# Linear layer inside the wide attention's last iterations, scan in the same block; routing, experts and combination in one block

## What was changed

The linear layer takes pairs of rows, and pairs 0 to 5 run inside iterations 12 to 15 of the wide attention and in its tail; pairs 6 and 7 run in the first steps of the scan. Its inverse roots are cut into single operations that stand between others. The scan joins the block of the two attentions, with PSUM banks shared by name. Its rows are normalised on GpSimd in place of ScalarE, and its gate is one VectorE operation in place of two GpSimd ones. The late weight products of the wide attention are reordered. Routing, experts and combination become one block, and a small Gelu at the end of routing precedes the experts' own. At the start of the wide attention two folds go ahead of the first normalised rows and of the slots' sum of squares.

```diff
+def scale_op(dve, m, stage, first, last, i):
+    cut = slice(first, last)
+    var, veps, rstd, tmp = m.mv[:, cut, 1], m.veps[:, cut], m.rstd[:, cut], m.tmp16[:, cut]
+    if i > 0:
+        dve.wait_ge(m.s_link, m.link_last[stage, first])
+    if i == 0:
+        for b in range(first, last):
+            ins = dve.bn_aggr(m.mv[:, b, :], m.bn[:, b, :])
+    elif i == 1:
+        ins = dve.tensor_scalar(veps, var, EPS, None, ALU.add)
+    elif i == 2:
+        ins = dve.tensor_scalar(rstd.bitcast(I32), veps.bitcast(I32), -0.5, RSQRT_MAGIC, ALU.mult, ALU.add)
+    elif i % 3 == 0:
+        ins = dve.tensor_tensor(tmp, rstd, rstd, ALU.mult)
+    elif i % 3 == 1:
+        ins = dve.scalar_tensor_tensor(out=tmp, in0=tmp, scalar=-0.5, in1=veps, op0=ALU.mult, op1=ALU.mult)
+    else:
+        ins = dve.scalar_tensor_tensor(out=rstd, in0=tmp, scalar=1.5, in1=rstd, op0=ALU.add, op1=ALU.mult)
...
+                if t == LIN0:
+                    late(pe, 0)
+                if t > LIN0:
+                    wait(pe, s.late_kept, 1)
+                    lin.turn(pe, t - LIN0 - 1)
...
+                if t > LIN0:
+                    lin.multiply(pe, t - LIN0 - 1)
...
+            b = B - 1
+            turn(b, 0)
+            late(pe, 2)
+            lin.turn(pe, 3)
+            late(pe, 3)
+            turn(b, 1)
+            lin.multiply(pe, 3)
+            pe.wait_ge(loaded[b % DEEP], 32 * (b // DEEP + 1))
+            pe.wait_ge(s.res, b)
+            mix(b, 0)
+            turn(b, 2)
+            lin.turn(pe, 4)
+            late(pe, 4)
+            late(pe, 5)
+            mix(b, 1)
+            lin.multiply(pe, 4)
+            late(pe, 6)
+            lin.turn(pe, 5)
+            mix(b, 2)
+            late(pe, 7)
+            lin.multiply(pe, 5)
...
+                top(t, 0)
+                if t == 9:
+                    stats_done(dve, m, "wide", 8)
+                if 9 <= t < 13:
+                    scale_ops(dve, m, "lin", 0, 8, 3 * (t - 9), 3 * (t - 8))
+                if t == 13:
+                    stats_done(dve, m, "wide", 12)
+                if 13 <= t:
+                    scale_ops(dve, m, "lin", 8, 12, 4 * (t - 13), 4 * (t - 13) + 2)
+                top(t, 1)
...
+                if t == LIN0:
+                    scale_made(dve, m, "lin", 0)
+                if t >= LIN0:
+                    lin.rows(dve, t - LIN0)
...
+                if t > LIN0:
+                    lin.add(dve, t - LIN0 - 1)
...
+            scale_made(dve, m, "lin", 8)
+            lin.rows(dve, 4)
+            lin.rows(dve, 5)
+            lin.add(dve, 3)
+            stats_done(dve, m, "lin", 8)
+            scale_ops(dve, m, "scan", 0, 8, 0, SCALE_OPS)
+            wait(dve, s.y, B)
+            dve.tensor_tensor(m.x[:, B - 1, :], m.x[:, B - 1, :], Y, ALU.add).then_inc(s.res, 1)
+            wait(dve, s.res, B)
+            row_stats(dve, m, "wide", B - 1)
...
+                if t == LIN0:
+                    keep_late(act, 0)
+                if t > LIN0:
+                    lin.keep(act, t - LIN0 - 1)
...
+                if t >= LIN0:
+                    lin.widen(act, t - LIN0)
+                if t > LIN0:
+                    lin.halve(act, t - LIN0 - 1)
...
+class LinearLayer:
+    def __init__(self, nc, ctx, mem, m, bank):
+        self.m, self.s = m, Sems(nc, ctx, "lin", "x8 xb xt xtc y yc xbias res")
+        sb = lambda n, dt: mem.enter_context(nc.sbuf_tensor(f"lin_{n}", [128, 2, 2, 128], dt))
+        self.x8, self.xb, self.xbT, self.y16 = sb("x8", FP8), sb("xb", BF16), sb("xbT", BF16), sb("y16", F16)
+        self.pXT = bank[:, 0:128].bitcast(BF16).rearrange("p (g c) -> p g c", g=2)
+        self.pY = bank[:, 256:512].rearrange("p (g c) -> p g c", g=2)
+    def rows(self, dve, p):
+        wait(dve, self.s.xb, p - 1)
+        for i in range(2):
+            ins = normalise(dve, self.m, self.x8[:, p % 2, i, :], 2 * p + i, saturate=False)
+        ins.then_inc(self.s.x8, 1)
+    def widen(self, act, p):
+        wait(act, self.s.x8, p + 1)
+        wait(act, self.s.xt, p - 1)
+        act.activation(self.xb[:, p % 2, :, :], self.x8[:, p % 2, :, :], ACT.Copy).then_inc(self.s.xb, 1)
+    def turn(self, pe, p):
+        wait(pe, self.s.xb, p + 1)
+        wait(pe, self.s.yc, p)
+        for i in range(2):
+            ins = pe.transpose(self.pXT[:, i, :], self.xb[:, p % 2, i, :], self.m.ident16[:, :])
+        ins.then_inc(self.s.xt, 1)
+    def keep(self, act, p):
+        wait(act, self.s.xt, p + 1)
+        wait(act, self.s.y, p - 1)
+        act.activation(self.xbT[:, p % 2, :, :], self.pXT, ACT.Copy).then_inc(self.s.xtc, 1)
+    def multiply(self, pe, p):
+        wait(pe, self.s.xtc, p + 1)
+        for i in range(2):
+            ins = pe.matmul(self.pY[:, i, :], self.xbT[:, p % 2, i, :], self.m.ffn_wT[:, :], start=True, stop=True)
+        ins.then_inc(self.s.y, 1)
+    def halve(self, act, p):
+        wait(act, self.s.y, p + 1)
+        wait(act, self.s.res, p - 1)
+        act.activation(self.y16[:, p % 2, :, :], self.pY, ACT.Copy).then_inc(self.s.yc, 1)
+    def bias(self, pool, p):
+        rows = self.m.x[:, 2 * p:2 * p + 2, :]
+        wait(pool, self.s.x8, p + 1)
+        pool.tensor_tensor(rows, rows, self.m.ffn_bias[:, :].unsqueeze(1).broadcast_to([128, 2, 128]), ALU.add).then_inc(self.s.xbias, 1)
+    def add(self, dve, p):
+        rows = self.m.x[:, 2 * p:2 * p + 2, :]
+        wait(dve, self.s.yc, p + 1)
+        wait(dve, self.s.xbias, p + 1)
+        dve.tensor_tensor(rows, rows, self.y16[:, p % 2, :, :], ALU.add).then_inc(self.s.res, 1)
+        wait(dve, self.s.res, p + 1)
+        for i in range(2):
+            row_stats(dve, self.m, "lin", 2 * p + i)
+def scan(nc, ctx, m, lin, before):
+    s = Sems(nc, ctx, "scan", "xn xt xtc pr thd thg th inp a h ht res")
+    G = 2
+    NS = B // G
+    with ExitStack() as tmp:
         sb = lambda n, sh, dt=F32: tmp.enter_context(nc.sbuf_tensor(f"ls_{n}", sh, dt))
...
         xn, xnT = sb("xn", [128, 2, G, 128]), sb("xnT", [128, 2, G, 128])
         th = sb("th", [128, 2, 3, G, 128])
         inp, a, h = sb("inp", [128, 2, G, 128]), sb("a", [128, 2, G, 128]), sb("h", [128, 2, G, 128])
...
+        pair = lambda bank, i: m.bank[bank][:, 256 * i:256 * i + 256].rearrange("p (g c) -> p g c", g=G)
+        pX = [pair(1, 0), pair(2, 0)]
+        pG = [(pair(3, 0), pair(3, 1), pair(0, 0)), (pair(4, 0), pair(4, 1), pair(6, 0))]
+        pH = pair(7, 0)
...
+            pe.wait_ge(before.ex, 3 * B)
+            turn_rows(0)
+            pe.wait_ge(before.ptc, 3 * B)
+            pe.wait_ge(before.late_kept, 8)
+            project(0)
+            turn_rows(1)
+            project(1)
+            pe.wait_ge(before.res, B)
+            lin.turn(pe, 6)
+            turn_rows(2)
+            lin.multiply(pe, 6)
+            turn_states(0)
+            project(2)
+            lin.turn(pe, 7)
+            turn_rows(3)
+            lin.multiply(pe, 7)
+            turn_states(1)
+            project(3)
+            for k in range(4, NS + 2):
+                turn_rows(k)
+                turn_states(k - 2)
+                project(k)
...
+            keep_rows(0)
+            keep_rows(1)
+            bend(0)
+            lin.widen(act, 6)
+            lin.widen(act, 7)
+            lin.keep(act, 6)
+            keep_rows(2)
+            lin.halve(act, 6)
+            bend(1)
+            lin.keep(act, 7)
+            keep_rows(3)
+            lin.halve(act, 7)
+            bend(2)
+            for k in range(3, NS):
+                keep_rows(k + 1)
+                bend(k)
...
+                    wait(pool, s.xt, k - 1)
                     for i in range(G):
...
+                        b = G * k + i
+                        ins = pool.tensor_scalar(xn[:, k % 2, i, :], m.x[:, b, :], m.mv[:, b, 0:1], m.rstd[:, b:b + 1],
+                                                 ALU.subtract, ALU.mult)
+                    ins.then_inc(s.xn, 1)
...
+            rows(0)
+            rows(1)
+            decay(0)
+            lin.bias(pool, 6)
+            lin.bias(pool, 7)
+            for k in range(2, NS + 1):
+                rows(k)
+                decay(k - 1)
...
+            def gate(k):
+                if inside(k, NS):
+                    wait(dve, s.th, k + 1)
+                    wait(dve, s.h, k - 1)
+                    dve.scalar_tensor_tensor(out=inp[:, k % 2, :, :], in0=th[:, k % 2, 0, :, :], scalar=1.0, in1=th[:, k % 2, 1, :, :],
+                                             op0=ALU.add, op1=ALU.mult).then_inc(s.inp, 1)
...
+            stats_done(dve, m, "wide", B)
+            scale_ops(dve, m, "lin", B - 4, B, 0, 3)
+            lin.add(dve, 4)
+            scale_ops(dve, m, "lin", B - 4, B, 3, 7)
+            lin.add(dve, 5)
+            scale_ops(dve, m, "lin", B - 4, B, 7, SCALE_OPS)
+            scale_made(dve, m, "lin", B - 4)
+            lin.rows(dve, 6)
+            lin.rows(dve, 7)
+            stats_done(dve, m, "lin", B - 4)
```

(180 more changed lines are left out.)

341 lines of the change are left out of this document (117 added, 224 removed).

## What the kernel has to compute

```python
# two decoder layers on x (16, 128, 128); per layer: x += attn(norm x); x += cross_attn(norm x, ctx); x += ffn(norm x)
# layer 0: self attention, 16 heads of 8; cross attention, 16 heads of 64 ("wide"); linear layer in e4m3
def _L0_ffn_ref(x, weight, bias):
    x_mat = quantize_e4m3(x2d, SCALE).astype(jnp.float16)
    w_mat = quantize_e4m3(weight, SCALE).astype(jnp.float16)
    return (x_mat @ w_mat.T).astype(jnp.float32) + bias
# layer 1: scan; cross attention, 16 heads of 8; mixture of experts with soft routing (8 experts, 64 slots)
def _L1_attn_ref(x, Wg, bg, Wv, bv, Wd, bd):
    g, v, d = x @ Wg + bg, x @ Wv + bv, x @ Wd + bd
    x_scan = jax.nn.sigmoid(g) * jnp.tanh(v)
    a = 0.001 + 0.998 * jax.nn.sigmoid(d)
    return _linear_scan(x_scan, a)      # h[s] = a[s] * h[s - 1] + x_scan[s]
```

## Where the time went without the edit

| | us |
|---|---|
| median of 3 runs | 719.42 (717.43 to 722.28) |
| the profiled execution, its time | 719.09 |
| its span, first to last instruction | 717.3 |
| PE (TensorE) busy | 637.6 (89%) |
| DVE (VectorE) busy | 455.6 (64%) |
| ACT (ScalarE) busy | 445.8 (62%) |
| POOL (GpSimd) busy | 227.1 (32%) |
| granted TensorE clock, mean | 0.957 |

### One profiled run, no edit

One profiled execution on the slowest core, in us unless ns is written; L12 is line 12 of the kernel. 1 busy time (PEld: TensorE's weight loads), 2 busy tenths in 40 slices (PEclk: granted clock), 3 DMA queues, 4 the chain that ended last, 5 costly groups with the idle time before them and its releaser, 6 DMA issues. The chain is left out here.

```text
span 717.3 us, 14214 instructions
## 1 busy us (share of the span) xinstructions
PE 637.6 (89%) x4394; PEld 461.6 (64%) x4394; DVE 455.6 (64%) x1231; ACT 445.8 (62%) x1474; POOL 227.1 (32%) x390
## 2 busy tenths in 40 slices
PE   3799999879999999999484999988689989999988
PEld 2567766566466667666352778876457646777688
DVE  3788989876556566656876788898588831122133
ACT  1689998853656656667482889988267754423400
POOL 2344554410212122223356767774022210000000
PEclk9999999989999999999777999999799999999999
DMA  5500000002364746433000000000200001101002
GB/s 148 146 1 2 2 1 3 1 2 59 93 155 117 165 109 152 105 90 91 0 1 0 2 3 1 3 2 2 89 1 2 0 1 45 31 29 53 20 1 58
DMA packets 56241, 32.06 MB, mean 45 GB/s; under 512 B 2291, under 2 KB 54508, under 8 KB 56172
## 3 DMA queue, kind: packets, MB, share of 16 engines
q1 hardware_dynamic: 55451, 30.69, 17.0%
q10 hardware_dynamic: 720, 0.52, 0.2%
HBM read 20.07 MB, written 11.14 MB: 44 GB/s over the span
## 5 line engine op out<-in xcount | busy, mean ns | idle before, releaser
L1225 POOL TENSOR_TENSOR wide_prob<-wide_prob,wide_rec 128x385 f32<-128x385 f32 (+1 forms) x48 | 41.9, 873 | 140.5 <-DVE wide_rec L1155 140.5
L787 ACT ACTIVATE self_prob<-self_pS,self_mx 128x128 f32<-128x128 f32 x256 | 73.7, 385 | 13.0 <-DVE self_mx L693 11.3
L1704 DVE TENSOR_TENSOR eo<-ex_pE,b 64x512 f32 (+1 forms) x32 | 22.0, 689 | 90.3 <-PE ex_pE L1671 90.1
L1686 ACT ACTIVATE ex_hT<-ex_pH,ex_b 128x512 f32<-128x512 f32 x64 | 41.5, 688 | 54.8 <-DVE ex_b L1697 41.4
L1234 ACT ACTIVATE wide_prob<-wide_pS,wide_mx 128x77 f32<-128x77 f32 x256 | 61.1, 349 | 19.0 <-DVE wide_mx L1148 18.7
L506 ACT ACTIVATE cross_prob<-cross_pS,cross_mx 128x77 f32<-128x77 f32 x256 | 63.7, 365 | 10.9 <-DVE cross_mx L419 10.8
L1671 PEld LDWEIGHTS ex_pE<-w,ex_hT 128*128 128x128 f32 x512 | 58.3, 192 | 3.3 <-issue 3.3
L1671 PE MATMUL ex_pE<-w,ex_hT 128*128 128x128 f32 x512 | 58.3, 275 | 0.0
L1660 PE MATMUL ex_pH<-slotsT,w 128*128 (+1 forms) x128 | 56.2, 593 | 1.5 <-PEq L1479 1.5
L693 DVE TENSOR_REDUCE self_mx<-self_pS 128x4 f32<-128x512 f32 x64 | 43.8, 685 | 18.1 <-PE self_pS L596 18.0
L426 DVE SCALAR_TENSOR_TENSOR cross_p<-cross_pT,cross_p 77x512 f16<-77x512 f32 x64 | 43.7, 684 | 13.9 <-ACT cross_p L513 13.8
(11 more groups left out here) (271 smaller groups left out, 1589.2 us busy)
## 6 DMA issues: line engine op xcount, KB each, us to landing
wide_mixed<-wide_mixed_hbm SPq DMA_DIRECT2D x16, 576.0 KB, 4.4
wide_mixed_hbm<-wide_made SPq DMA_DIRECT2D x10, 512.0 KB
w<-in_L_ffn_w_dram SPq DMA_DIRECT2D x16, 256.0 KB, 2.9
wide_mixed_hbm<-wide_made SPq DMA_DIRECT2D x6, 384.0 KB
x<-in_x_dram SPq DMA_DIRECT2D x4, 256.0 KB, 3.3
out_dram<-cb_res SPq DMA_DIRECT2D x4, 256.0 KB, 2.3
wide_mixed_hbm<-wide_made SPq DMA_DIRECT2D x6, 128.0 KB
wide_mixed_hbm<-wide_made SPq DMA_DIRECT2D x7, 104.0 KB
```

What stands on the lines that cost most here:

```text
L787: ins = act.activation(prob[:, g, i, :], SC(v)[:, i, :], ACT.Exp, bias=mx[:, g, i:i + 1])
L1225: pool.tensor_tensor(heads(t, g), heads(t, g), rec[:, t % 2, own(g)].unsqueeze(2).broadcast_to([128, HEADS[g], C2]), ALU.mult).then_inc(s. ...
```

## Expected

VectorE was taken to bound the kernel where the change acts. 10 us saved less about 3 given back leaves 7, plus 2 for the merged blocks: 710 us predicted, between 703 and 716, chance 0.70 of over 1% faster.

## Measured

The edit saved 1.3% of the run time.

The changed kernel takes 709.45 us (median of 4 runs, 709.17 to 709.53) against 718.42 us: a ratio of 0.9866, 95% interval 0.9826 to 0.9905. That is 9 us, or 1.3%, faster.

The account below looks back on a forecast made before the run.

Parts of the forecast that it names:

- VectorE bounds the stretch of linear layer and scan: Between wide attention and cross attention, 44.4 us: VectorE is busy for 14.1 and 22.1 us, more than any other engine.
- 11 us of its work move away: VectorE's quantised rows, adds and statistics, and one inverse root move into the wide attention: 11 of 36.2 us.
- 31 us remain, taken as 34 us long: VectorE's work left behind the wide attention, gate and one more root included; 10 us less than 44.4.
- 3 us are given back in the wide attention's last rows: Added TensorE and ScalarE work and longer VectorE stretches ahead of the softmax cost about 3 us over four iterations and tail.
- its strongest rival: VectorE's additions delay the last iterations' maxima over 2 us each, GpSimd's rows pace the scan: near 721 us; no separate chance.
- The merged blocks bring 2 us: Routing, experts and combination: partly hiding the Gelu table load and shortening the gap ahead of the combination save 2 us together.
- part of the Gelu table load of 1.28 us: The merged blocks were to hide this load partly; its share of the 2 us was not given separately.
- The shorter gap: The gap of 1.97 us ahead of the combination was to shrink, within the 2 us for the merged blocks.
- 7 us for linear layer and scan: Net gain there: 10 us less behind the wide attention, about 3 us given back inside it.

## Afterwards

### Why the prediction was right, and by which steps it was not

The total was right, 710 us for 709.45, but several of its steps were off, and their errors nearly cancel, which is luck. The main cause of the gain is that the linear layer runs beside the wide attention: with its pairs 0 to 5 put back behind it the kernel took 718.69 us, as slow as the kernel before (719.01 us, measured beside it). By stretches of the two profiles the gain has three parts: linear layer and scan 3.8 us (8.6 saved behind the wide attention, 4.8 paid inside it), a new order of VectorE's work at the start of the wide attention 3.6 us, and the merged blocks 2.4 us.

1. *VectorE bounds the stretch of linear layer and scan; 11 us of its work move away, 31 us remain, taken as 34 us long.* The work was well counted: VectorE is busy there for 29.3 us. The bound was wrong. The stretch takes 36.5 us, in part because the pairs of the scan are tied in a ring: GpSimd's normalised rows, TensorE's transpose, ScalarE's copy and first tanh, GpSimd's decay, and then the next rows, some 3.6 us a pair on GpSimd. VectorE's scans come every 3.5 us on average where the kernel before needed 2.7. With nothing changed but ScalarE's order, the first tanh ahead of the next pair's copy, the kernel took 706.44 us, 3.0 less, with the same VectorE work. That opened the ring in part: the stretch became 33.7 us long, VectorE is still idle for 4.4 of them, and what holds those is not shown. The ring can be read from the trace: GpSimd waited 12.5 us in total for the first tanh, which stood on ScalarE behind a copy of rows that GpSimd had to make, though in a step from the middle of the scan its own product had been done for 2.7 us. The Trainium skill has the rule in "PSUM — Partial Sum Buffer", section Engine vs sequencer instructions: "ScalarE/VectorE/GpSimdE queues are strict FIFO." The trace agrees, with those 2.7 us in which the tanh stood behind the copy.

2. *The overlap pays, and 3 us are given back in the wide attention's last rows.* This is the main cause as predicted, with one term too small. In the changed kernel the overlap is worth 9.2 us (718.69 against 709.45). It must pay for a slower scan, whose first steps also hold the linear layer's last two pairs: from the scan's first step to cross attention 28.2 us pass where the kernel before took 21.7. The prediction gave GpSimd's rows as pace of the scan to its strongest rival, "at its old rate"; the scan became slower than that, and the overlap outweighed it. What the wide attention lost was 4.8 us, not 3, of them 1.3 to 1.5 us in each of three rows: VectorE's share rose from 21.4 of 37.5 us to 33.3 of 42.3. Its quantised rows and adds stand ahead of sums and maxima that ScalarE and GpSimd wait for; that this order is what costs the 4.8 us was not tested by itself, but 5.7 us came back when the six pairs left.

3. *The merged blocks bring 2 us, of them part of the Gelu table load of 1.28 us.* The size was about right (2.4 us by the stretches, 3.5 us when three blocks were put back, of which 2.7 are accounted for), the make-up was not. The experts' stretch became shorter by 0.47 us, which is the gap at its end (1.97 us before, 1.49 now), so the table load was hidden before: TensorE fills four banks ahead of ScalarE, 0.87 us each, and its weight loads waited only 0.37 us for it. The shorter gap was forecast. The larger part, 1.65 us, is the pace of the combination behind it, which was not: before, TensorE idled for 1.97 us at the block's edge, its clock in the combination was 0.91 on average, and the first results came 1.6 and 1.1 us apart in place of 0.8 and 0.9. With an idle of 1.49 us the clock stayed at 1.00. With three blocks again the combination took 16.16 us, as before, and the kernel 712.95 us. The load itself takes 1.28 us in either place. The Trainium skill ("ScalarE: Activation LUTs", section What ACT_TABLE_LOAD costs) gives 1283 ns, which the trace confirms.

4. *Left out:* the folds, products of weights at the start of the wide attention, moved ahead of two normalised rows and the slots' sum of squares on VectorE. The prediction did not price this edit at all. Put back alone it took the kernel to 714.08 us, 4.6 more. In the kernel before, VectorE kept TensorE waiting 3.34 us at that place; the clock over the folds behind the wait was 0.55, and they ran at about half the pace. The change cut the wait to 1.37 us and the clock stayed at 1.00.

So the sum of the prediction, 7 us for linear layer and scan and 2 for the blocks, should have read 3.8, 2.4 and 3.6 for the folds. That 710 was met is due to offsetting errors: without the folds the kernel would have taken about 713 us, still within the range of 703 to 716, but less than 1% faster. The late weight products' new order and the cutting up of the inverse roots were not put back alone, so their shares are open.

### What to carry to other kernels

When work moves to another engine, follow one item around all queues: if the path returns to an engine whose next instruction stands behind a wait in it, the items are in a ring, and the period is the sum of the ring (here some 3.6 us a pair, with GpSimd busy for 2.1 of them), not the busiest engine's share. Reordering one queue so that the early result leaves first can open it, as it did here in part, for 3 us. A saving can also hide a loss in the same stretch: cut it at an event in its middle, as at the first scan here (15.1 us less ahead of it, 6.5 more behind it). And price a wait ahead of TensorE together with the clock behind it, small edits at the edge of a stage included: here waits of 1.97 and 3.34 us were followed by 1.6 and 1.7 us lost in slow products.

### What the runs showed of the hardware

GpSimd's normalised row (128x128, subtract and multiply by two values per partition) took 0.8 us, and VectorE's, of the same shape and types, 0.3 (two rows in 0.60 us). GpSimd's decay, 128x256 with two constants, took 0.41 us in the changed kernel, double the elements in half the time. In the kernel before the same decay mostly took 0.57 us, and adding a constant to a tile of that shape 0.85:

```profile
373.62 0.57 POOL L1413 TENSOR_SCALAR ls_a<-ls_th 128x256 f32<-128x256 f32 x1
...
374.27 0.85 POOL L1415 TENSOR_SCALAR ls_th<-ls_th 128x256 f32<-128x256 f32 x1
```

What makes the difference is not shown, and the profile's durations on GpSimd are rough. The Trainium skill ("GPSIMD Engine Reference", section 4.1 Engine selection) calls an elementwise operation with one input roughly line-rate on GpSimd. The rows, 2.7 times VectorE's time, do not agree with that; the decay has no counterpart on VectorE in these kernels to be held against.
